# Opening waits, first transfers and constants rearranged in an eight-core vision tower kernel, with a new order of the steps

**Profile.** How to read it: one execution, slowest core, us unless ns; L and a number is a source line. 1 busy time by engine, 2 the same in 40 slices (tenths; PEclk the granted TensorE clock), 3 DMA queues, 4 the chain that set the end, 5 groups by cost and what they waited for, 6 DMA issues and landing times. The chain is left out here.

```text
span 275.6 us, 9179 instructions; the slowest of 8 cores (272.4 to 275.6 us)
## 1 busy us (share of the span) xinstructions
PE 259.8 (94%) x3418; PEld 215.3 (78%) x3418; DVE 230.6 (84%) x574; ACT 173.2 (63%) x322; POOL 86.6 (31%) x136
## 2 busy tenths in 40 slices
PE   7799999999979999999989899999999999999992
PEld 7688887877858876787977787787977778798982
DVE  7654888789996798889797998888698968899995
ACT  3043678485864999876578787887684787622200
POOL 7350525172655160224555020112530101423210
PEclk9999999999985899999999999999999999999999
DMA  6922242527154340530143023304243610100010
GB/s 163 275 91 57 78 92 50 120 74 169 38 134 97 99 121 6 130 115 8 20 91 90 3 48 75 85 12 106 88 102 107 179 46 22 32 30 29 2 36 27
DMA packets 28116, 21.71 MB, mean 79 GB/s; under 512 B 12495, under 2 KB 24933, under 8 KB 28073
## 3 DMA queue, kind: packets, MB, share of 16 engines
q1 hardware_dynamic: 25369, 16.50, 24.3%
q10 hardware_dynamic: 2704, 4.62, 6.3%
HBM read 13.89 MB, written 6.08 MB: 72 GB/s over the span
## 5 line engine op out<-in xcount | busy, mean ns | idle before, releaser
L1662 DVE TENSOR_REDUCE nm<-P 99x4 fp32r<-99x788 f32 x48 | 45.1, 970 | 2.1 <-PE P L1326 1.8
L1486 ACT ACTIVATE PA<-P 99x792 f32<-99x792 f32 x48 | 37.9, 831 | 9.1 <-PE P L1342 8.9
L1460 ACT ACTIVATE S<-P 99x792 int16<-99x792 f32 x48 | 39.1, 827 | 5.7 <-PE P L1353 4.6
L1852 DVE SCALAR_TENSOR_TENSOR acc<-P,gate,acc 128x192 f32<-128x192 f32 (+1 forms) x91 | 36.5, 415 | 2.4 <-DVE gate L1832 0.3
L1432 PE MATMUL P<-ones 99*99 99x99 f32 x188 | 24.9, 261 | 1.5 <-DVE W_map_low L815 1.1
L1217 PE MATMUL P<-W_map_high,XT_high 128*99 128x192 f32 x96 | 25.2, 263 | 1.2 <-POOL xTC_low L1931 0.8
L1432 PEld LDWEIGHTS P<-ones 99*99 99x99 f32 x188 | 20.4, 166 | 5.2 <-DVE W_map_low L815 1.3
L1218 PE MATMUL P<-W_map_low,XT_high 128*99 128x192 f32 x96 | 24.2, 252 | 0.0
L1219 PE MATMUL P<-W_map_high,XT_low 128*99 128x192 f32 x96 | 24.2, 252 | 0.0
L1257 PE MATMUL P<-We_high,xTC_high 128*128 128x384 f32 (+3 forms) x52 | 21.0, 405 | 1.2 <-DVE acc L1852 1.0
L1363 PE MATMUL P<-SB,vB 99*32 99x198 f32 x384 | 21.6, 336 | 0.4 <-DVE SB L812 0.4
(11 more groups left out here) (193 smaller groups left out, 714.6 us busy)
## 6 DMA issues: line engine op xcount, KB each, us to landing
heads_scratch<-parts SPq DMA_DIRECT2D x30, 148.5 KB, 3.0
stB<-heads_scratch SPq DMA_DIRECT2D x15, 297.0 KB, 3.3
XT<-x_dram ACTq DMA_DIRECT2D x12, 294.0 KB, 3.2
qk_high<-nm SPq DMA_DIRECT2D x96, 0.8 KB
XT<-x_dram SPq DMA_DIRECT2D x4, 294.0 KB, 7.8
SB<-w_e_dram SPq DMA_DIRECT2D x3, 384.0 KB, 4.5
out_dram<-acc SPq DMA_DIRECT2D x5, 192.0 KB
PA<-wmap_dram SPq DMA_DIRECT2D x2, 288.0 KB, 4.2
```

Source lines behind the costliest of these rows:

```text
L1460: return nc.scalar.activation(dst, src, ACT.Copy, scale=scale)
L1486: nc.scalar.activation(PA[0:T, (PAIRS * i + p) % D_PARTS].rearrange("p h c r -> p h (c r)"), bank(f"soft.psc{p // 2}", i, p % 2)[0:T, :, 0 ...
L1662: v.tensor_reduce(nm[:, i % D_MAX, p], scores[:, :, :, 1:], AX.X, ALU.max, negate=True)\
L1852: v.scalar_tensor_tensor(acc[r, d, t, :], bank(f"experts.pe{u}", i)[r, o + e * W:o + (e + 1) * W], gate[r, i % D_XTC, t, 2 * q + e:2 * q + ...
```

**Starting point.**

| what | before |
|---|---|
| device time, three runs | 278.36 us median, 277.49 lowest, 293.33 highest |
| the profiled execution: device time | 277.44 us |
| its span, slowest core (4); fastest cores (1 and 2) | 275.6 us; 272.4 us |
| granted TensorE clock, mean: cores 0 and 4 | 1.000 and 0.981 |
| busy: PE / DVE / ACT / POOL | 259.8 / 230.6 / 173.2 / 86.6 us |
| products of ones, planned before steps (L1432) | 188, 24.9 us busy |
| products of ones at the start (L1437) | 44 matmul records, 5.95 us from 1.85 us on |
| SyncE's transfers of image patches | 4, 294 KB each, median 7.8 us to landing |

**Computes.**

```
tokens = concat(class_token, patches @ W_map.T + b_map) + positions      # 196 patches of 768
x = (tokens - mean) / sqrt(var + 1e-5) * ln_w + ln_b                     # mean and var over the image
h = tokens + softmax(q k / 4) v                                          # 12 heads of 16
h = concat(cls_tok, h)                                                   # 198 rows
h = h + fixed_point_attention(layernorm(h))                              # every result rounded and clipped
y[e] = layernorm(h) @ expert_w[e].T + expert_b[e]
out = h + sum over the two largest e of w[e] * y[e]
```

**Patch.**

1. In TensorE's loop the planned products of ones move ahead of the waits that only the first use of a step has (`first_need`).
2. ScalarE's queue issues image 0's two halves, at the head of its program; SyncE's queue issues the map's halves and then the addends.
3. GpSimd's constants are split: those that are needed first stand at the head, the others become a step of the plan, `consts.later` (table: 5.1 us), placed behind the first image's steps on GpSimd. The first `soft.pmx`, the first `soft.H0` and image 1's `embed.xn` have it as a predecessor in the table.
4. The products of ones at the very start go from 22 to 14.
5. Numbers of the table and of the engines' begin times are altered, and SEQUENCE is another one: nearly all positions differ and some steps have another engine. The plan's banks and its products of ones follow from it.

```diff
-    add("embed.xn", "DVE", (536, 630), f"embed.rstd embed.xw soft.pz2-{D_XP}")
-    add("embed.pxT0", "PE", (310, 540), "embed.xn", "G", "embed.xT0")
+    add("embed.xn", "DVE", (536, 630), f"embed.rstd embed.xw soft.pz2-{D_XP} consts.later@1")
+    add("embed.pxT0", "PE", (360, 590), "embed.xn", "G", "embed.xT0")
...
-        add(f"soft.pmx{g}", "PE", (270, 450), "soft.hi0 soft.hi1", "SS", f"soft.mx{2 * g} soft.mx{2 * g + 1}")
+        add(f"soft.pmx{g}", "PE", (270, 450), "soft.hi0 soft.hi1 consts.later", "SS", f"soft.mx{2 * g} soft.mx{2 * g + 1}")
...
-    either("soft.H0", {"POOL": (555, 592), "DVE": (265, 358)}, "soft.H")
+    either("soft.H0", {"POOL": (555, 592), "DVE": (265, 358)}, "soft.H consts.later")
...
-            ("x1", "DMA", (0, 4200), ""),
-            ("W_map0", "DMA", (5700, 5700), ""), ("W_map1", "DMA", (1500, 1500), "setup.W_map0"), ("addends", "DMA", (5600, 5600), "setup.W_map1"),
-            ("Wa", "DMA", (2000, 2000), "setup.addends"), ("rest", "DMA", (7500, 7500), "setup.Wa"), ("biases_e", "SP", (1950, 5000), "setup.rest"),
+            ("W_map0", "DMA", (4200, 4200), ""), ("W_map1", "DMA", (2200, 2200), "setup.W_map0"), ("addends", "DMA", (3600, 3600), "setup.W_map1"),
+            ("Wa", "DMA", (1500, 1500), "setup.addends"), ("rest", "DMA", (4500, 4500), "setup.Wa"), ("biases_e", "SP", (1950, 5000), "setup.rest"),
...
+    once.append(("consts.later", {"POOL": (5100, 5150)}, None, None, []))
...
-    BEGIN = {"POOL": 8600.0, "PE": 7300.0}
+    BEGIN = {"POOL": 3950.0, "DVE": 4250.0, "PE": 5700.0}
...
     SEQUENCE = {
...
-        "embed.ptok0": "7T 36T 87T 172T 236T 345T 485T 564T",
-        "embed.ptok1": "18T 47T 100T 173T 248T 359T 493T 579T",
+        "consts.later": "58P",
+        "embed.ptok0": "13T 35T 92T 171T 230T 351T 501T 561T",
+        "embed.ptok1": "15T 51T 107T 177T 238T 360T 513T 569T",
...
-        return {"SP": (600, 1500 if place else 5000)} if step[:-1] == "move.x" and place < 2 else engines
+        if step[:-1] == "move.x" and place < 2:
+            return {"SP": (600, 1500)} if place else {"ACT": (500, (4300, 6000)[int(step[-1])])}
+        return engines
...
-        FIRST_CONSTS, ONES_MADE, FIRST_FILLERS = len(fills), 2, 22
+        FIRST_CONSTS, ONES_MADE, FIRST_FILLERS = len(fills), 2, 14
...
             for k in (0, 1):
                 weights([(W_map[:, 3 * k:3 * k + 3], wmap[:, 3 * k:3 * k + 3])], map_loaded[k])
-                patches(sp, 0, k)
...
             for step, i in plan.order["PE"]:
                 name, k = numbered(step)
+                kept_streaming(step, i)
                 for need in first_need.pop(step if step in first_need else name, ()):
                     pe.wait_ge(*need)
-                kept_streaming(step, i)
                 run[step if step in run else name](i, *k)
...
+            for k in (0, 1):
+                patches(act, 0, k)
             act.wait_ge(consts_made, ONES_MADE)
             copy(act_scrap[:], ones[0:1, 0:1])
...
-            for made, (ap, value) in enumerate(fills):
-                q.memset(ap, value).then_inc(consts_made, 1)
-                pool.wait_ge(consts_made, made + 1)
-            for made, rows in enumerate(bias_ones, len(fills)):
...
+            def later_constants(i):
+                filled(FIRST_CONSTS, len(fills))
+                for made, rows in enumerate(bias_ones, len(fills)):
...
+            filled(0, FIRST_CONSTS)
             first_need = {"embed.xw": [(addends_loaded, 16 * ADDENDS)]}
             run = {**Either(pool, "POOL").steps(), "embed.rstd": embed_rstd, "embed.xc": tokens_centred,
                    "embed.xw": tokens_weighted, "qkv.rstd": qkv_rstd, "route.rstd": route_rstd,
-                   "setup.place": placing}
+                   "setup.place": placing, "consts.later": later_constants}
```

More of the change, by code:

```diff
@@ L100, in step_table @@
     for k in (0, 1):
-        add(f"move.x{k}", "ACT", (420, 4200), f"load.high{k}-{D_XT} load.low{k}-{D_XT} {'setup.x1@first' if k else ''} setup.addends@1 setup.rest@2")
+        add(f"move.x{k}", "ACT", (420, 4200), f"load.high{k}-{D_XT} load.low{k}-{D_XT} setup.addends@1 setup.rest@2")
         either(f"load.high{k}", {"ACT": (585, 690), "DVE": (680, 770)}, f"move.x{k} embed.ptok1-1")
@@ L115, in step_table @@
     add("embed.xw", "POOL", (1080, 1110), "embed.xc")
-    add("embed.xn", "DVE", (536, 630), f"embed.rstd embed.xw soft.pz2-{D_XP}")
-    add("embed.pxT0", "PE", (310, 540), "embed.xn", "G", "embed.xT0")
+    add("embed.xn", "DVE", (536, 630), f"embed.rstd embed.xw soft.pz2-{D_XP} consts.later@1")
+    add("embed.pxT0", "PE", (360, 590), "embed.xn", "G", "embed.xT0")
     either("embed.xT0", {"ACT": (397, 492), "DVE": (480, 580)}, "embed.pxT0 soft.pqk-1")
-    add("embed.pxT1", "PE", (115, 330), "embed.xn", "G", "embed.xT1")
+    add("embed.pxT1", "PE", (160, 375), "embed.xn", "G", "embed.xT1")
     either("embed.xT1", {"ACT": (215, 340), "DVE": (274, 368)}, "embed.pxT1 soft.pqk-1")
@@ L138, in step_table @@
         either(f"soft.z{g}", {"ACT": (232, 345), "DVE": (274, 365)}, f"soft.pz{g} soft.pzt-1")
-    add("soft.pzt", "PE", (1080, 1265), "soft.z0 soft.z1 soft.z2 setup.wv", "S", "soft.hm")
+    add("soft.pzt", "PE", (1130, 1315), "soft.z0 soft.z1 soft.z2 setup.wv", "S", "soft.hm")
     add("soft.rden", "DVE", (225, 315), "soft.pzt")
@@ L199, in step_table @@
     for u in range(NE):
-        add(f"experts.pe{u}", "PE", (900, 1090), f"experts.pe{u - 1} experts.pe{u - 2}" if u >= 2 else "experts.pe0" if u else "route.low setup.bias1_e", "G", f"experts.acc{u}")
+        add(f"experts.pe{u}", "PE", (945, 1135), f"experts.pe{u - 1} experts.pe{u - 2}" if u >= 2 else "experts.pe0" if u else "route.low setup.bias1_e", "G", f"experts.acc{u}")
         add(f"experts.acc{u}", "DVE", (775, 873), f"experts.pe{u} " + (
@@ L563, in named @@
             return name, -1
-        if name.startswith("setup."):
+        if name.startswith(("setup.", "consts.")):
             return name, 0
@@ L1925, in placing, with filled @@
                     .then_inc(pool_done["setup"], 1)
-            for made, (ap, value) in enumerate(fills):
-                q.memset(ap, value).then_inc(consts_made, 1)
-                pool.wait_ge(consts_made, made + 1)
-            for made, rows in enumerate(bias_ones, len(fills)):
-                q.tensor_copy(rows, ones[BIAS, 0:1].to_broadcast([B_LOW + 1 - B_HIGH, rows.shape[1]]))\
-                    .then_inc(consts_made, 1)
-                pool.wait_ge(consts_made, made + 1)
+            def filled(first, last):
+                for made, (ap, value) in enumerate(fills[first:last], first):
+                    q.memset(ap, value).then_inc(consts_made, 1)
+                    pool.wait_ge(consts_made, made + 1)
+            def later_constants(i):
+                filled(FIRST_CONSTS, len(fills))
+                for made, rows in enumerate(bias_ones, len(fills)):
+                    q.tensor_copy(rows, ones[BIAS, 0:1].to_broadcast([B_LOW + 1 - B_HIGH, rows.shape[1]]))\
+                        .then_inc(consts_made, 1)
+                    pool.wait_ge(consts_made, made + 1)
+            filled(0, FIRST_CONSTS)
             first_need = {"embed.xw": [(addends_loaded, 16 * ADDENDS)]}
```

**Outcome.** The edit cost 2.2% of the run time.

The changed kernel takes 283.4 us (282.63 to 283.76, four runs), the kernel before 277.49 us beside it (275.76 to 278.36, three runs). Some executions run several per cent slower with the cores of one die at a lower clock; all times here are medians of the others. The ratio is 1.022 with a 95% interval of 1.0152 to 1.0288: slower, by 2.2%; whether by more than 2% the interval leaves open. The profiled execution took 283.75 us; its span is 281.4 us on the slowest core (7) and at least 279.2 us on every core.

What follows compares the result with a forecast made beforehand. TensorE was taken to bound the kernel after the opening, so opening savings shift the rest forward: 2.4 + 1.5 - 0.5 - 0.3 = 3.1 us from 277.5 us, predicting 274.4 us, range 271.3 to 277.5 us.

Steps and rivals of the forecast that it cites:

- zero for the new order: In the middle of the kernel: the new order of steps was charged nothing, neither gain nor cost.
- 1% of the 236 us: In the full middle: new waits from the order, tuned by a table, would at 1% eat the 3.1 us gain.
- A new order in the middle has little idle time to win: After the opening: TensorE is busy for 23.49 of 24 us, later 47.35 of 48 us, so reordering gains little.
- the first two terms: In the opening: 2.4 us from products of ones plus 1.5 us from image 0's second half, first tokens 3.9 us sooner.
- the discount for the addends: In the opening: addends, landing just before 13.23 us, must come sooner too; 0.5 us taken off the gain.
- Products of ones moved ahead of the wait, 2.4 us: In the opening: 28 products run inside the wait for the map's low part, saving about 2.4 us.
- Image 0's second half 1.5 us sooner: In the opening: patches no longer between the map's halves in one queue, so the second half comes about 1.5 us sooner.
- Constants moved behind image 0's steps, 0.3 us: On GpSimd just ahead of the first score products: 5.1 us of constants by the table, charged as 0.3 us lost.

**Why the prediction was wrong.**

**The main cause: the new order of the steps, which was charged with nothing.** The prediction summed the opening to 3.1 us of gain, put zero for the new order, and named it as the way to a slower end ("1% of the 236 us" would eat the gain; 1% is 2.4 us and would leave 0.7 us of it). With every other part of the change kept and only the old order put back, the kernel took 276.41 us; with the new order it took 283.4 us. So the order costs 7.0 us, 2.5%, and turns a gain of 0.3% into a loss of 2.2%. That step failed.

**How the order costs it.** It sets splits of patches (into a high and a low part) and small steps on VectorE and GpSimd late or side by side. TensorE then waits: 5.6 us idle from 40 to 90 us on core 0 against 3.4 us before, with places of 1.51, 1.01 and 1.47 us. After them the granted clock is at half (1.2 GHz) for 10 us or more on all cores around 84 to 96 us, and on seven cores it had fallen for a shorter time between 60 and 70 us; before the change three cores had one such fall. From the first tokens to the last gates TensorE's own products, those that the result needs, take 230.8 us instead of 222.6 us in the mean of the cores, and it is idle for 10.9 us instead of 8.1 us. With 25 more products of ones (matmuls whose results are unused, set into the idle places), which cut the idle time from 40 to 90 us to 3.4 us, the clock stayed at full there on all cores, the own products took 223.9 us, and the kernel took 280.45 us, 2.95 us less than 283.4 us. So 6.9 of the 8.2 us by which the own products grew are the lower clock, and the idle places bring it about; keeping the clock was not free, as the products of ones took 5.0 us more. With one split moved ahead the kernel took 281.26 us. With GpSimd held back three times until VectorE had written normed tokens, it took 280.54 us. The same order put alone into the kernel before took 291.0 us, with up to four falls of the clock on a core; that the order holds only with the opening for which it was made fits this, but was not tried further.

**"A new order in the middle has little idle time to win" was right, and was read only one way.** A TensorE that is busy for 47 of 48 us has little to win and much to lose. The kernel's own plan (the table of durations by which the steps are laid out) couldn't warn: evaluated for the two kernels it gives 257.25 us both times, and under the changed kernel's table it gives 261.87 us for the old order, so it holds the new one to be 4.6 us better, where the chip shows it 7.0 us worse. Its table has one duration for VectorE's normed tokens `xp` (0.54 us, 0.63 us until the waiting step may go) whatever GpSimd does meanwhile, where the chip took up to 2.16 us, and no clock.

**The opening: right in direction, mis-sized.** The first image's tokens were to come 3.9 us sooner by the first two terms, 3.4 us after the discount for the addends, and came 0.9 us sooner in the mean of eight cores (15.43 to 14.52 us). The parts:
- Products of ones moved ahead of the wait, 2.4 us: the block is indeed out of the way (2.69 us of records became 0.87 us), but mostly because the plan sets 2 products there instead of 14 (the prediction's 28 are matmul records, two for each product), not because 14 run inside the wait. What the move alone is worth was not tried. The second half of the embedding begins 1.5 us sooner in the mean (13.56 to 12.07 us). Part was paid back: with 14 products instead of 22 at the start TensorE was idle for 2.41 us before the first embedding product on core 7, and the matmuls of the first half then took 0.37 us each instead of 0.25 us on seven of the eight cores; on core 7 the granted clock was at half (1.2 GHz) from 10 to 12 us. That the shorter start brings this was not tried by itself.
- Image 0's second half 1.5 us sooner: no. Its split starts at 8.87 us in the mean of eight cores, against 8.79 us before. Two queues instead of one moved nothing here; that the same bytes have to pass at the same time would explain it, but was not tried. The Trainium skill has a rule that fits ("Trainium Kernel Development and Optimization", section Key Constraints): transfers issued from several engines run on the same 16 DMA engines and interleave, and only the issue time is saved. The trace agrees, with 8.87 against 8.79 us.
- Addends, a discount of 0.5 us: too small. VectorE adds them at 13.08 us in the mean, against 13.02 us before, and on three of the eight cores the first tokens now follow straight on this step.
- Constants moved behind image 0's steps, 0.3 us: no wait of TensorE on them is among its idle places, and with the old order the kernel that has them there is faster than before.

With the old order the whole rest of the change is worth 0.9 us by the medians (277.28 to 276.41 us), not 3.1 us.

**What to carry to other kernels.**

- Where one engine is busy nearly throughout (47 of 48 us here), a new order of the steps is the riskiest part of a change. Price it by the trace, and run it apart from the rest: putting the old order back was the run that settled this case.
- A schedule made by a table with fixed durations must know which operations slow each other when they run at the same time, and that idle places of TensorE can cost more than their length because the clock may follow: here 2.8 us more of idle time came with 8.2 us more for the same products. Slack ahead of one step that TensorE waits for, a split moved ahead, gave 2.1 us.
- Look at the edges of a window: one wait of 1.47 us across the end of 40 to 90 us makes 3.4 us of idle time look like 2.1 us, and a fall of the clock that begins a few us earlier looks less deep between 84 and 96 us.
- Before crediting a transfer with a second queue, look whether the bytes ahead of it get fewer.

**What the runs showed of the hardware.**

VectorE's `xp`, an operation with two inputs from SBUF, and a GpSimd operation that reads SBUF too don't run side by side; the one that starts second waits. In the changed kernel `xp` took 1.52, 1.18 and 2.16 us next to such work of GpSimd and 0.61 us alone. Next to GpSimd's MEMSETs, which read nothing, it took 0.62 us (at 20.01 us on core 0). The kernel before has both orders of arrival: once `xp` came second (1.59 us at 108.80 us), and here GpSimd did and was stretched (1.65 us instead of 1.30 us), timeline of core 0:

```profile
30.99 0.61 DVE L1646 SCALAR_TENSOR_TENSOR xp<-xn,rstdA,lnb 99x384 f32<-99x384 f32 x1
31.18 1.65 POOL L815 TENSOR_TENSOR XT_low<-XT,XT_high 128x588 fp32r<-128x588 f32 x1 [0.35 <-ACT XT_high L812]
```

The Trainium skill has this as a rule ("SBUF — State Buffer", section SBUF: two separate sides): the port pair that the two share is an exclusive lock, held by whichever starts first for the whole instruction, and a VectorE operation with two SBUF inputs takes part in this only against a GpSimd operation that reads SBUF. The trace agrees, with 0.62 us beside the MEMSETs, with 2.16 us where two GpSimd operations followed one on the other beside `xp`, and 0.61 us once they were held back.

The clock of TensorE can fall without any long idle place: in the changed kernel no place between 16 and 110 us is longer than 1.53 us on any core, and the granted clock was at 0.50 for 10 us or more on all eight. It stayed at 1.00 between 72 and 96 us on all cores when products of ones cut the idle time from 40 to 90 us to 3.4 us, with the place of 1.52 us still there, and it still fell when the split moved ahead had left 4.4 us. What decides is not shown: in the kernel before five cores kept the clock, and cores 4, 6 and 7 lost it at about 81 us behind the same idle places of 0.81 and 0.50 us. So one core doesn't show how near an order is to such a fall; all eight are to be looked at.
